# Both directions of a recurrence in one 1024-column instruction, and an order of its own for the last image

**Trace summary.** The page is one execution under the profiler, slowest core; times in us unless marked ns, Lnnn a source line. Parts: engine busy times, 40 slices in busy tenths (PEclk is TensorE's granted clock), DMA queues, the critical chain, the costliest instruction groups (busy, mean ns, idle before and its releaser), DMA issues.

```text
span 1975.7 us, 28487 instructions
## 1 busy us (share of the span) xinstructions
PE 1588.3 (80%) x9860; PEld 1048.0 (53%) x9860; DVE 1545.3 (78%) x2799; ACT 1091.4 (55%) x1906; POOL 38.5 (2%) x37
## 2 busy tenths in 40 slices
PE   0899988899879988889979988799979988874154
PEld 0785775367635675357734675367634675421011
DVE  5334587988889887978889887988889787986875
ACT  1222364756556654756547664766557654554564
POOL 5000000000000000000000000000000000000000
PEclk9999999899989999899998999899988999876566
DMA  3203111122012021221112120221111020000001
GB/s 83 76 26 89 42 49 34 54 60 58 25 51 72 25 65 31 57 62 40 42 39 68 41 65 23 54 71 36 47 45 46 17 57 23 17 16 16 0 0 32
DMA packets 40866, 86.61 MB, mean 44 GB/s; under 512 B 11824, under 2 KB 18768, under 8 KB 38416
## 3 DMA queue, kind: packets, MB, share of 16 engines
q1 hardware_dynamic: 40720, 84.73, 15.9%
HBM read 36.19 MB, written 12.58 MB: 25 GB/s over the span
## 4 chain that ended last, share of the span: by engine, by line
PE 37%; issue 32%; DVE 17%; ACT 12%; DMA 1%; SPq 1%; POOL 0%; DVEq 0%; ACTq 0%; POOLq 0%
PE bank L541 23%; PE bank L533 4%; PE bank L588 2%; PE bank L639 2%; ACT bx L869 2%; PE bank L645 2%; ACT ax L870 2%; PE bank L653 2%; DVE p_run L1231 2%; ACT ax L874 2%; ACT bx L873 1%; DVE ex L1225 1%; DVE q_run L1216 1%; DVE dk L1266 1%; DVE bx L1221 1%
## 5 line engine op out<-in xcount | busy, mean ns | idle before, releaser
L541 PE MATMUL bank<-wq_a,x_a 128*128 128x192 f16 (+1 forms) x2376 | 423.7, 249 | 53.6 <-DVE cols L1343 30.0
L541 PE MATMUL bank<-wq_b,x_b 128*128 128x192 f16 (+1 forms) x2376 | 423.0, 249 | 0.0
L776 ACT ACTIVATE qkT<-bank,pix_mask 128x192 f32<-128x192 f32 (+1 forms) x264 | 109.3, 417 | 408.7 <-PE bank L541 408.0
L541 PEld LDWEIGHTS bank<-wq_a,x_a 128*128 128x128 f16 (+1 forms) x2376 | 238.9, 101 | 85.1 <-issue 53.3
L541 PEld LDWEIGHTS bank<-wq_b,x_b 128*128 128x128 f16 (+1 forms) x2376 | 236.9, 100 | 35.1 <-issue 34.5
L541 PE MATMUL bank<-v_a,a_a 128*96 128x512 f16 x576 | 227.1, 394 | 13.9 <-DVE low L1132 8.1
L541 PE MATMUL bank<-v_b,a_b 128*96 128x512 f16 x576 | 224.9, 391 | 0.0
L1216 DVE TENSOR_TENSOR_SCAN q_run<-ax,q_run,bx 96x512 f32<-96x512 f32 x128 | 159.3, 1272 | 35.0 <-ACT ax L874 34.2
L653 PE MATMUL bank<-hbuf,par 96*96 96x512 f32 x128 | 84.6, 796 | 123.2 <-DVE hbuf L1174 123.2
L533 PE MATMUL bank<-xs,kvr_scaled 96*96 96x512 f32 x256 | 134.4, 651 | 50.5 <-ACT kv L766 42.3
L1042 DVE SCALAR_TENSOR_TENSOR v_acc<-xn_m,dws,v_acc 96x378 f32<-96x378 f32 (+3 forms) x256 | 139.9, 595 | 25.6 <-ACT v_acc L804 25.6
(11 more groups left out here) (170 smaller groups left out, 2932.7 us busy)
## 6 DMA issues: line engine op xcount, KB each, us to landing
xst<-x SPq DMA_DIRECT2D x56, 384.0 KB, 3.7
xs<-x SPq DMA_DIRECT2D x15, 768.0 KB, 7.5
x_b<-x_a SPq DMA_DIRECT2D x32, 195.0 KB, 2.5
x_c<-low SPq DMA_DIRECT2D x96, 65.0 KB, 2.0
out<-xs SPq DMA_DIRECT2D x8, 768.0 KB, 4.3
out<-xs SPq DMA_DIRECT2D x16, 384.0 KB, 4.0
v_b<-v_a SPq DMA_DIRECT2D x16, 195.0 KB, 2.5
v_c<-low SPq DMA_DIRECT2D x48, 65.0 KB, 2.1
```

The costliest lines, as they stand in the source:

```text
L541: mm = pe.matmul(dst, stationary, moving, start=(i == 0), stop=(i == n - 1))
L776: act.activation(qkT[0:m, i % QRING, :], QBANK[RING_BANK["q", i]][0:m, 0:QK], ACT.Copy, scale=pix_mask[0:m, i:i + 1]).then_inc(qk_evac, 1)
```

**Starting point.**

| | before |
|---|---|
| median of 3 runs | 1978.6 us (1975.48 to 1981.08) |
| profiled execution, time / span | 1977.89 / 1975.7 us |
| busy share PE / DVE / ACT | 80% / 78% / 55% |
| chain that ended last, by engine | PE 37%, issue 32%, DVE 17%, ACT 12% |
| instructions PE / DVE / ACT | 9860 / 2799 / 1906 |

**Computes.**

```python
def wkv_scan(w, u, k, v):
    def step(carry, kv_t):
        p, q, o = carry
        kt, vt = kv_t
        no = jnp.maximum(o, u + kt)
        A = jnp.exp(o - no)
        Bw = jnp.exp(u + kt - no)
        y = (A * p + Bw * vt) / (A * q + Bw)
        no2 = jnp.maximum(w + o, kt)
        A2 = jnp.exp(w + o - no2)
        B2 = jnp.exp(kt - no2)
        return ((A2 * p + B2 * vt, A2 * q + B2, no2), y)
...
    k = jnp.einsum('btc,dc->btd', xs, Wk)
    v = jnp.einsum('btc,dc->btd', xs, Wv)
    r = jnp.einsum('btc,dc->btd', xs, Wr)
    x_fwd = wkv_scan(real_w, u, k, v)
    x_bwd = jnp.flip(wkv_scan(real_w, u, jnp.flip(k, 1), jnp.flip(v, 1)), 1)
    h = jax.nn.sigmoid(r) * (0.5 * (x_fwd + x_bwd))
    mu = jnp.mean(h, axis=-1, keepdims=True)
    var = jnp.var(h, axis=-1, keepdims=True)
    h = (h - mu) * jax.lax.rsqrt(var + LN_EPS) * ln_g + ln_b
    out = jnp.einsum('btc,dc->btd', h, Wo)
...
x = x + attention_block(_gn(x))
x = x + recurrence_block(_gn(x))
```

**Change tried.** The two directions' buffers become halves of one buffer, so that every elementwise step on VectorE and ScalarE handles both directions in one instruction of 1024 columns; the scans stay one per direction, and the backward half is now kept in pixel order and scanned with a reversed view. The copies of carries (one column each) are merged too, and so is the split of the input, two chunks to an instruction. Matmuls stay at 512 columns, and their PSUM banks are addressed in twos. Semaphores now count pairs instead of directions. In an overlapped image k of both directions is projected into banks 4 and 5, copied out, and then v into the same banks.

The last image (`ALONE`) gets another table of slots, with pairs 6 slots apart; its k, v and r projections use banks 0 to 3; its Exp for `ex` comes after the two that feed the scan. Its last pair goes direction by direction from the square on, and its last four chunks are stored in four transfers instead of two. The output convolution's banks are rotated by two.

The core of the diff:

```diff
-ALONE = dict(pairs=[9, 17, 22, 27, 32, 38, 45, 52], max=0, diff=0, exp=3, scan=6, weigh=6, sums=6, den=7, num=6, y=8, r=8,
-             sigmoid=8, gate=9, centre=10, square=11, var=12, rstd=13, norm=13, wo=14, last=15)
+ALONE = dict(pairs=[7, 13, 19, 25, 31, 37, 43, 49], max=0, diff=0, exp=2, scan=5, weigh=5, sums=8, den=6, num=8, y=9, r=5,
+             sigmoid=7, gate=10, centre=10, square=11, var=12, rstd=13, norm=13, wo=14, last=16)
...
+def kv_slot(times, n):
+
+    if times is ALONE:
+        return max(GN2["bias"], times["pairs"][n // 4] - 4)
+    return times["pairs"][n // 4] - 3 + n % 4 // 2
+
+
+def final(times, j):
+
+    return times is ALONE and j == PAIRS - 1
...
-        o_run = [sb(f"o_run{d}", [C, CHUNK + 1]) for d in range(2)]
-        p_run = [sb(f"p_run{d}", [C, CHUNK + 1]) for d in range(2)]
-        q_run = [sb(f"q_run{d}", [C, CHUNK + 1]) for d in range(2)]
-        dk = [sb(f"dk{d}", [C, CHUNK]) for d in range(2)]
-        bx = [sb(f"bx{d}", [C, CHUNK]) for d in range(2)]
-        ax = [sb(f"ax{d}", [C, CHUNK]) for d in range(2)]
-        ex = [sb(f"ex{d}", [C, CHUNK]) for d in range(2)]
-        rden = [sb(f"rden{d}", [C, CHUNK]) for d in range(2)]
-        y_kept = [sb(f"y_kept{d}", [C, HALF, CHUNK]) for d in range(2)]
-        gate = [sb(f"gate{d}", [C, CHUNK]) for d in range(2)]
-        hbuf = [sb(f"hbuf{d}", [C, CHUNK]) for d in range(2)]
-        sq = [sb(f"sq{d}", [C, CHUNK]) for d in range(2)]
-
-        bank = [ctx.enter_context(nc.psum_tensor(f"bank{i}", [128, 512], F32)) for i in range(8)]
+        o_run, p_run, q_run = (sb(f"{n}_run", [C, 2 * RUN]) for n in "opq")
+        dk, bx, ax, ex, rden, gate, hbuf, sq = (
+            sb(n, [C, 2 * CHUNK]) for n in ("dk", "bx", "ax", "ex", "rden", "gate", "hbuf", "sq"))
+        y_kept = sb("y_kept", [C, NCH, CHUNK])
+
+        banks = [ctx.enter_context(nc.psum_tensor(f"banks{i}", [128, 2 * 512], F32)) for i in range(4)]
+        bank = [banks[i // 2][:, i % 2 * 512:(i % 2 + 1) * 512] for i in range(8)]
+        PROJ, OUT = banks[2][0:C, :], banks[3][0:C, :]
+        LONE_K, LONE_V, LONE_R = banks[0][0:C, :], banks[1][0:C, :], banks[0][0:C, :]
...
+                if times is ALONE and slot == store_slots(times)[1] - 1:
+                    sp.wait_ge(fin, HALF * B - 1)
+                    for c in (1, NCH - 2):
+                        sp.dma_start(out[B - 1, :, c * CHUNK:(c + 1) * CHUNK], xslot(b, c)).then_inc(stored[0], 16)
                 if slot == store_slots(times)[1]:
-                    sp.wait_ge(fin, NCH * (b + 1))
-                    store(b, 2)
-                    store(b, 1)
+                    if times is ALONE:
+                        sp.wait_ge(fin_first, 1)
+                        sp.dma_start(out[B - 1, :, N - CHUNK:N], xslot(b, NCH - 1)).then_inc(stored[2], 16)
+                        sp.wait_ge(fin, HALF * B)
+                        sp.dma_start(out[B - 1, :, 0:CHUNK], xslot(b, 0)).then_inc(stored[1], 16)
+                    else:
+                        sp.wait_ge(fin, HALF * (b + 1))
+                        store(b, 2)
+                        store(b, 1)
...
-            def project_kv(b, n):
-
-                chunk, which = ORDER[n // 2], n % 2
+            def project_kv(b, n, times):
+
+                j, which, d = n // 4, n % 4 // 2, n % 2
                 if n == 0:
                     pe.wait_ge(kvr_ready, 2 * b + 1)
-                if n < 2 and before(b):
-                    pe.wait_ge(ln_var, NCH * b - 3 + n)
-                if n >= 2:
-                    pe.wait_ge(kv_evac, 2 * NCH * b + n - 1)
-                if n in (4, 5) and before(b):
-                    pe.wait_ge(ln_var, NCH * b - 5 + n)
-                pe.matmul(bank[4 + n % 2][0:C, :], kvr_scaled[:, which * C:(which + 1) * C], xslot(b, chunk),
+                if times is ALONE:
+                    if n == 0:
+                        pe.wait_ge(bias_sb, b + 1)
+                    if j:
+                        pe.wait_ge(kv_evac, NCH * b + n // 2 - 1)
+                else:
+                    if which or j:
+                        pe.wait_ge(kv_evac, NCH * b + n // 2)
+                    if which == 0 and j < 2 and before(b):
+                        pe.wait_ge(ln_var, HALF * b - 1 + j)
+                pe.matmul(side(proj_of(times, which), d), kvr_scaled[:, which * C:(which + 1) * C], xslot(b, chunk_of(j, d)),
...
                 j = at(slot, times, "var", HALF)
                 if j is not None:
+                    if times is ALONE:
+                        pe.wait_ge(ln_var, lnu(b, j))
+                    pe.wait_ge(gate_ready, lnu(b, j) + 1)
                     for d in range(2):
-                        pe.wait_ge(sq_ready, lnu(b, j, d) + 1)
-                        pe.wait_ge(gate_ready, lnu(b, j, d) + 1)
-                        pe.matmul(bank[4 + d][0:C, :], chan_avg, sq[d][:], start=True, stop=True).then_inc(var_done, 1)
...
-                    for d in range(2):
-                        act.wait_ge(d_ready, unit(b, j, d) + 1)
-                        if j > 0:
-                            act.wait_ge(num_ready, unit(b, j - 1, d) + 1)
-                        elif before(b):
-                            act.wait_ge(num_ready, unit(b, 0, 0))
-                        act.activation(bx[d][:], dk[d][:], ACT.Relu, bias=rw, scale=-1.0)
-                        act.activation(ax[d][:], dk[d][:], ACT.Relu, bias=decay).then_inc(excess, 1)
-                        act.activation(ex[d][:], dk[d][:], ACT.Exp, bias=uc).then_inc(bonus_ready, 1)
-                        act.wait_ge(excess, unit(b, j, d) + 1)
-                        act.activation(bx[d][:], bx[d][:], ACT.Exp, scale=-1.0)
-                        act.activation(ax[d][:], ax[d][:], ACT.Exp, scale=-1.0).then_inc(exps, 1)
+                    act.wait_ge(d_ready, unit(b, j) + 1)
+                    if j or before(b):
+                        act.wait_ge(num_ready, unit(b, j))
+                    act.activation(bx[:], dk[:], ACT.Relu, bias=rw, scale=-1.0)
+                    act.activation(ax[:], dk[:], ACT.Relu, bias=decay).then_inc(excess, 1)
+                    if times is not ALONE:
+                        act.activation(ex[:], dk[:], ACT.Exp, bias=uc).then_inc(bonus_ready, 1)
+                    act.wait_ge(excess, unit(b, j) + 1)
+                    act.activation(bx[:], bx[:], ACT.Exp, scale=-1.0)
+                    act.activation(ax[:], ax[:], ACT.Exp, scale=-1.0).then_inc(exps, 1)
+                    if times is ALONE:
+                        act.activation(ex[:], dk[:], ACT.Exp, bias=uc).then_inc(bonus_ready, 1)
...
+                    if final(times, j):
+                        for d, ready, done in ((0, rstd_first, hn_first), (1, rstd_ready, hn_ready)):
+                            dve.wait_ge(ready, 1 if d == 0 else lnu(b, j) + 1)
+                            dve.tensor_tensor(side(sq, d), side(OUT, d), side(sq, d), ALU.mult).then_inc(done, 1)
+                    else:
+                        dve.wait_ge(rstd_ready, lnu(b, j) + 1)
+                        dve.tensor_tensor(sq[:], OUT, sq[:], ALU.mult).then_inc(hn_ready, 1)
...
+                j = at(slot, times, "y")
+                if j is not None:
+                    dve.wait_ge(r_ready, unit(b, j) + 1)
+                    dve.wait_ge(num_ready, unit(b, j) + 1)
+                    dve.tensor_tensor(ypair(j) if j < HALF else before_t(p_run), before_t(p_run), halves(rden[:]),
+                                      ALU.mult).then_inc(y_ready, 1)
+                    if j >= HALF:
+                        dve.wait_ge(y_ready, unit(b, j) + 1)
+                        if j > HALF or before(b):
+                            dve.wait_ge(hc_done, 2 * lnu(b, j))
+                        dve.tensor_tensor(halves(hbuf[:]), before_t(p_run), ypair(j), ALU.add).then_inc(h_sum, 1)
...
+                    dve.wait_ge(kv_evac, NCH * b + min(2 * j + 2, NCH))
+                    dve.wait_ge(q_ready, 2 * unit(b, j) + 2)
+                    dve.wait_ge(bonus_ready, unit(b, j) + 1)
+                    dve.tensor_tensor(halves(bx[:]), halves(bx[:]), kpair(b, 1, j), ALU.mult).then_inc(bv_ready, 1)
+                    dve.scalar_tensor_tensor(out=before_t(q_run), in0=halves(ex[:]), scalar=W_MAX, in1=before_t(q_run),
+                                             op0=ALU.min, op1=ALU.add).then_inc(den_ready, 1)
+                    dve.scalar_tensor_tensor(out=halves(ex[:]), in0=halves(ex[:]), scalar=W_MAX, in1=kpair(b, 1, j),
+                                             op0=ALU.min, op1=ALU.mult).then_inc(ev_ready, 1)
```

More of the change, by code:

```diff
@@ L74 @@
 HALF = NCH // 2
+RUN = CHUNK + 2
 GRAM_LAG = 1
@@ L310, in chunk_of, with two, side, proj_of @@
             return j if d == 0 else NCH - 1 - j
[L312 to L318, removed]
-            return v[:, ::-1] if d else v
+        def two(t, first, second):
+            end = second + (1 if second > first else -1)
```

(122 more changed lines are left out.)

267 lines of the change are left out of this document (107 added, 160 removed).

**Outcome.** Change in run time: -1.6%.

The kernel after takes 1948.91 us (median of 4 runs, 1943.84 to 1950.03), beside 1979.84 us before: ratio 0.9842, 95% interval 0.9821 to 0.9863. The profiled execution took 1950.03 us, span 1948.1 us.

A forecast was written before the change was run, and what follows sets the result against it. It took TensorE as the nearer bound in overlapped images, with VectorE close, and saw VectorE idling in the late tail. 1978.6 less 7 (overlapped images) and 26 (tail) gave 1945.6 us; it predicted 1945 us, range 1922 to 1967.

The forecast's parts named there:

- the larger term: Last image's tail, after about 1770 us: 26 us saved, from laid-over idle time, fewer instructions, and the last pair's split.
- The new order recovers 17 us of 33 us idle: Late pairs of the tail: next pair's scans and weighing cover the chain before sq, recovering 17 of about 33 us.
- Fewer, longer instructions save 6 us in the tail: Tail, over eight pairs: merging both directions into fewer, longer instructions saves 6 us.
- the start-up saved: Merged instructions: 0.06 to 0.08 us saved per merged VectorE pair, some 0.2 us per merged ScalarE pair.
- a merged consumer waiting for both scans: Merged consumers lose the second direction's latency cover; after this, perhaps 3 us of VectorE work saved per overlapped image.
- The last pair's split and smaller stores give 3 us: End of the tail: splitting the last pair by direction and storing in smaller pieces saves 3 us.
- The overlapped images gain 7 us: Overlapped images: part of the saved VectorE work reaches TensorE through its hbuf wait, 1 us per image, 7 in all.
- One longer copy of k or v takes part back: Overlapped images: TensorE's projections wait for one longer ScalarE copy instead of two short ones, offsetting part of the gain.
- The way to the other side: Overlapped images: TensorE stalls behind 1024-column producers, 5 us each; tail gains only 20; 1994 us. Slower by over 0.3%: 0.07.

**Why the prediction was right, and where its parts were not.**

The main cause of the measured 30.9 us (1979.84 to 1948.91 us) is the last image's table of slots. It puts the next pair's scans and weighing into VectorE's queue between a late pair's gate and its norm, so that VectorE works while TensorE and ScalarE go through centre, square, variance, Ln and Exp. It was tested alone, with the new banks in place: in the kernel that keeps one direction per instruction and has all of the last image's changes, putting back only the old table lengthened the tail, the time from the last image's group-norm rstd on GpSimd to the end, from 182.0 to 212.3 us and the median from 1941.20 to 1972.97 us (ratios to the kernel before 0.9806 and 0.9965). VectorE's wait for that chain grew from 10.4 to 39.9 us. Whether the new table gains as much in the old banks was not tried. Merging the directions is no cause of the gain: with the last image as before, the merged kernel took 1991.62 us (ratio 1.0059, interval 1.0036 to 1.0083).

Point by point:

- Forecast 1945 us (1922 to 1967), measured 1948.91 us. The total was right, and the tail was rightly named as the larger term, 26 us forecast and 30.5 us measured in the profiles. Inside it the parts were off and cancelled, so that the total came out this close is luck.
- "The new order recovers 17 us of 33 us idle": right mechanism, mis-sized. The table alone is worth 30.3 us of tail, and together with the other changes to the last image 38.9 us, all directions kept apart. The 33 us came from doubling one window of 50 us (16.7 us idle, nearly all of it before two norms). The last image's four late pairs waited 23.8 us for their norms; but the last pair of the image before waited 11.25 us more, the o scans waited 11.5 us for the copies of k and v, and in all VectorE was idle for 62.2 us of the tail, of which 34.2 us are left. What went is not chain but idle time: in one late pair from gate to norm it is 11.9 us after and 11.7 us before, and the idle part fell from 10.43 to 0.60 us.
- "Fewer, longer instructions save 6 us in the tail": wrong in sign. Merging lengthens the tail by 8.4 us under the new order (182.0 to 190.4 us) and by 5.9 us under the old one (220.9 to 226.8 us). The forecast priced the start-up saved, 0.06 to 0.08 us per merged pair on VectorE, and that size was right (one 1024-column instruction starts the next after 1.14 us, two of 512 columns after 1.20 us). The 0.2 us it put on a merged pair on ScalarE had no row behind it and came close: two single ones let the next start after 1.22 us, a merged one after 1.06 us. It allowed for a merged consumer waiting for both scans, but in the sum of the overlapped images only. In the tail that is the larger effect: a dependent merged instruction starts after 1.32 us instead of 1.18 us for two single ones, and the q scan waits 2.83 us per early pair for ScalarE instead of 0.59 and 1.12 us. An early pair goes from 16.6 to 17.8 us, and a late one from 11.23 to 11.92 us between gate and norm.
- "The last pair's split and smaller stores give 3 us": mis-sized. Merging the last pair's steps again cost 8.2 us of tail and 8.3 us of median; 6.5 us of it lie between its gate and its last addition. But the forecast was a saving on the kernel before, where these steps already went by direction: from the last gate to the end of the last addition that took 13.2 us there, 18.5 us with all merged and 12.0 us after. So the split mostly takes back what merging costs, and saves about 1 us on the kernel before. The smaller stores were not measured by themselves.
- "The overlapped images gain 7 us": they gained nothing. The last rstd came at 1752.7 to 1757.8 us in the three kernels with all overlapped work merged and at 1754.3 to 1756.5 us in the four with none. Merging does take work off VectorE, 20.2 us in four images (759.4 to 739.2 us, 5 us per image where 3 were forecast). The step that failed is the way from there to TensorE, its wait for hbuf: over four images it is 28.7 to 31.6 us in the four merged kernels and 22.3 to 26.7 us in the four others, so it grew.
- "One longer copy of k or v takes part back": it took all. TensorE's wait for these copies grew too, from 11.9 to 18.8 us per four images. With k and v alone projected and copied one direction at a time again, each into a bank of its own, it was 11.9 us, the last rstd came at 1747.59 us and the median was 1940.05 us. So this handing over costs 9 to 10 us of 1949 us, and the other changes to the overlapped images together seem to save some 7 us before the tail (1754.81 to 1747.59 us). That rests on one profile; the same overlapped work scatters by 5 us between profiles, and the medians, 8.9 us apart, support it. The saving is not where the forecast had it: four overlapped images in the middle took 891.8 us in that kernel and 891.1 to 893.9 us in those with nothing merged. Some 3 us of it lie in the last stretch before the tail (215.2 to 216.9 us from mark to mark in every merged kernel, 218.6 to 218.7 us in the others); the cause is open.
- The way to the other side (TensorE stalls behind 1024-column producers, 5 us per image) exists in kind: for k and v it cost 1.5 us per image (10.2 us over seven), and the wait for hbuf grew as well.

On the page "VectorE: DVE Perf Modes" of the Trainium skill, the section on the errata of SBUF-source ops says that each instruction pays a fixed latency, once for a large tile and per tile for small ones, and gives (N+151)/0.96 ns for an fp32 tensor_tensor. The mean durations here agree closely: 678 ns at 512 columns and 1215 ns at 1024, where the formula has 691 and 1224 ns. The durations alone promise 0.14 us per merge, two times 678 less 1215 ns; the starts promise 0.06 us, since two independent instructions overlap; in a chain of dependent ones each merged step starts its successor 0.14 us later (1.32 instead of 1.18 us).

**What to carry to other kernels.**

Price a merge by the distances between starts, not by durations or instruction counts, and look at what follows: two independent halves of a dependent chain hide each other's latency and let the consumer start on the first, and one long instruction takes both away. Where one engine idles at a fixed point of each pass while a chain runs on others, measure that idle stretch and look for the next pass's work that fits into it; the order in the queues was worth 30.3 us here, and the start-up costs saved by merging did not pay for its waits. Near a serial end, and where a producer and TensorE hand one PSUM bank back and forth, small pieces were faster here (8 and 9 us). A kernel that keeps the directions apart in the last image and merges them elsewhere, with k and v single, was not run.

**What the hardware showed.**

About half the number of VectorE's instructions left the time of a chain unchanged: 10.01 us merged and 9.99 us single from norm to q scan in a late pair. ScalarE did get faster: a 512-column activation with a bias from memory takes 0.71 to 0.72 us and lets the next start after 0.61 us, a 1024-column one takes 1.13 to 1.15 us, and its busy time fell by 91 us over the kernel. It was not the bound (55% busy before), and no run traces a gain to it.

With the last pair split, TensorE's clock was high for the last product; with it merged again, it was low. The windows of that product (stretch, span, busy PE, PEld, DVE, ACT, POOL, PEclk, DMA, GB/s), in the kernel after and with the last pair merged:

```profile
1942.00:1945.00 3.00, 2.20 (x4) 0.49 (x4) 1.93 (x4) 0.88 (x2) 0.00 (x0) 1.00 0.00 0
```

```profile
1943.00:1947.00 4.00, 3.69 (x4) 0.92 (x4) 0.27 (x1) 0.00 (x0) 0.00 (x0) 0.50 0.00 0
```

A granted clock of 1.00 is the level of 2.4 GHz, 0.50 that of 1.2 GHz. Ahead of the rise TensorE had been busy with hardly a pause from 1934.84 to 1941.5 us, with the two directions' centring and variance; in the other kernel it paused 1.2 us after the centring and 3.5 us after the variance, and the clock stayed low. The four products took 2.2 us in one and 3.73 us in the other. That the pauses decide was not tested by itself.

The new order also changed the clock inside the late pairs. It puts the product for r between centring and variance, so that TensorE works without a pause in each of the first three late pairs (from 1893.90 to 1902.29 us in one), and the four variance products take 1.88 us, where before they took 3.25, 3.73, 2.03 and 2.81 us in the four late pairs. Over the tail the granted clock went from 0.59 to 0.63 and TensorE's busy time from 94.3 to 83.1 us. How much of the gain needs this was not taken apart; the chain from gate to norm got no shorter by it.
